# Where TensorE's loop is cut, and where tile 14's layer 1 stands around the last Gram

**Profile.** How to read it: one execution, slowest core, us unless ns; L and a number is a source line. 1 busy time by engine, 2 the same in 40 slices (tenths; PEclk the granted TensorE clock), 3 DMA queues, 4 the chain that set the end, 5 groups by cost and what they waited for, 6 DMA issues and landing times.

```text
span 384.2 us, 14837 instructions
## 1 busy us (share of the span) xinstructions
PE 348.0 (91%) x6476; PEld 324.9 (85%) x6476; DVE 232.8 (61%) x134; ACT 153.2 (40%) x393; POOL 261.6 (68%) x284
## 2 busy tenths in 40 slices
PE   1876794989999999999999999999999999998977
PEld 1765794978998899988999899988999889987866
DVE  5794968557880969446990868528891678702330
ACT  1686161244432454234532454224532544223613
POOL 6777777777777777777777777777777777771000
PEclk9999696999999999999999999999999999999999
DMA  7993297223332222323222223323222222210000
GB/s 168 254 224 77 66 266 208 69 66 79 70 79 63 66 72 72 74 59 75 68 76 62 68 69 75 75 55 71 72 71 66 62 53 56 55 54 18 3 3 2
DMA packets 23798, 31.10 MB, mean 81 GB/s; under 512 B 6706, under 2 KB 17858, under 8 KB 23772
## 3 DMA queue, kind: packets, MB, share of 16 engines
q0 software_dynamic: 8832, 18.11, 18.8%
q1 hardware_dynamic: 14908, 12.62, 13.3%
q10 hardware_dynamic: 32, 0.01, 0.0%
HBM read 30.70 MB, written 0.01 MB: 80 GB/s over the span
## 4 chain that ended last, share of the span: by engine, by line
PE 84%; issue 6%; DVE 4%; ACT 3%; DMA 1%; SPq 0%; ACTq 0%; DVEq 0%
PE psT L634 37%; PE psG L683 13%; PE psM L715 12%; PE psT L653 8%; PE psM L728 7%; PE psM L706 3%; DVE hot L535 3%; PE psM L736 2%; DMA raw<-tbl 1%; DVE low L550 1%; PE psM L696 1%; ACT psM L361 1%; ACT high L362 1%; ACT emb L399 1%; PE psT L715 0%
## 5 line engine op out<-in xcount | busy, mean ns | idle before, releaser
L328 POOL DMA_INDIRECT rows<-tbl,idx x272 | 256.9, 945 | 83.8 <-issue 79.8
L535 DVE TENSOR_TENSOR hot<-ids_here,psR 125x2048 fp32r<-125x2048 int16 (+1 forms) x70 | 169.2, 2451 | 14.2 <-PE psT L634 9.7
L561 DVE STREAM_TRANSPOSE gram<-psG 128x864 f32<-128x864 f32 (+1 forms) x32 | 43.3, 1437 | 114.1 <-PE psG L683 114.1
L634 PE MATMUL psT<-hot,high 125*128 125x256 f32 x596 | 88.6, 293 | 12.7 <-issue 5.2
L634 PEld LDWEIGHTS psT<-hot,high 125*128 125x128 f32 x596 | 77.4, 193 | 16.1 <-issue 11.4
L634 PE MATMUL psT<-hot,low 125*128 125x256 f32 x596 | 84.1, 285 | 0.0
L634 PEld LDWEIGHTS psT<-hot,low 125*128 125x128 f32 x596 | 77.5, 192 | 0.0
L389 ACT COPY emb<-psT 128x128 f32<-128x128 f32 x70 | 28.5, 408 | 107.3 <-PE psT L634 99.6
L683 PE MATMUL psG<-emb 128*27 128x27 f32 x4096 | 54.8, 194 | 8.5 <-issue 4.2
L683 PEld LDWEIGHTS psG<-emb 128*27 128x27 f32 x4096 | 45.0, 105 | 18.4 <-issue 12.5
L399 ACT COPY emb<-psT 128x512 f32<-128x512 f32 (+1 forms) x80 | 43.7, 559 | 18.9 <-PE psT L653 18.8
(11 more groups left out here) (38 smaller groups left out, 124.2 us busy)
## 6 DMA issues: line engine op xcount, KB each, us to landing
ids_here<-picks SPq DMA_DIRECT2D x70, 64.0 KB, 3.2
rows<-tbl,idx POOLq DMA_INDIRECT x272
raw<-tbl SPq DMA_DIRECT2D x6, 448.0 KB
raw<-tbl SPq DMA_DIRECT2D x3, 560.0 KB
rows<-dense SPq DMA_DIRECT2D x16, 64.0 KB
w1p<-w_pairs SPq DMA_DIRECT2D x1, 702.0 KB
gram<-w_dense SPq DMA_DIRECT2D x1, 512.0 KB, 8.3
w2s<-w SPq DMA_DIRECT2D x1, 512.0 KB
```

The lines of the kernel that those rows point to most:

```text
L328: pool.indirect_dma_start(out=rows[q][:, s, :], out_offset=None, in_=tables[f], in_offset=bass.IndirectOffsetOnAxis(ap=idx[:, tile, f:f + ...
L535: nc.vector.tensor_tensor(hot[k % HOTS][:, 0:ch, :], ids_here[k][0:KR, :].unsqueeze(1).broadcast_to([KR, ch, 2 * P]), psR[0:KR, row_at[ch] ...
L561: nc.vector.transpose(dst, src).then_inc(gram_turned, 1)
L634: last = nc.tensor.matmul(bank[:, 0:2, :], part, one, start=(m == 0), stop=(m == len(parts) - 1))
```

**Timings so far.**

| | before |
|---|---|
| time, median of 3 | 384.29 us (384.23 to 385.07) |
| profiled execution | 386.0 us, span 384.2 us, mean granted clock 0.982 |
| TensorE busy | 348.0 us, 91% |
| VectorE, ScalarE, GpSimd busy | 61%, 40%, 68% |
| chain that ended last | PE 84%, issue 6%, DVE 4%, ACT 3%, DMA 1% |
| Gram matmuls (L683) | 54.8 us in 4096, idle before them 8.5 us, 4.2 of it "issue" |
| instruction queue q8 | 19 packets, 0.31 MB |

**Reference program.**

```python
e = jnp.stack([tbl_0[ids[:, 0]], ..., tbl_25[ids[:, 25]]], axis=1)       # 2048 x 26 x 128
sd = jnp.einsum('bfd,bd->bf', e, dense)
ss = jnp.einsum('bfd,bgd->bfg', e, e)
z = jnp.concatenate([dense, sd, ss[:, iu, ju]], axis=1)                  # iu < ju
h = jnp.concatenate([z, dense], axis=1)                                  # 607 columns
h = jnp.maximum(h @ W_top1 + b_top1, 0.0)                                # 512
h = jnp.maximum(h @ W_top2 + b_top2, 0.0)                                # 256
y = h @ W_top3
```

**Patch.** TensorE's program alone is cut differently: the first step of pair 1 stands ahead of the loop, each pass of the loop holds the second step of a pair and the first step of the next, and the sequence for tile 15 follows the loop at once. In that sequence the five turns of tile 15 are spread over three stages instead of four, and the last Gram's first half, layer 1's dense part and half of its pair part for tile 14, the Gram's second half, and the other half of layer 1 follow one another. ScalarE's program follows the new stages. Every matmul of before is still there.

```diff
-LAST_STAGES = [[("turn", 0)], [("turn", 1), ("turn", 2)], [("turn", 3)], [("turn", 4)]]
+LAST_STAGES = [[("turn", 0), ("turn", 1)], [("turn", 2), ("turn", 3)], [("turn", 4)]]
...
             fill(final, 1, LAST_STAGES[2], False, False)
             take_features(final, 0)
-            fill(final, 1, LAST_STAGES[3], False, False)
             hidden1(final, 0)
...
-            def layer1_dense(pair, q, where=h1_whole):
+            def layer1_dense(pair, q, where=h1_whole, ms=range(M1)):
...
-                for m in range(M1):
+                for m in ms:
...
+            step(1, 0, True)
             with pe.Fori(1, PAIRS_OF_TILES - 1) as pair:
-                step(pair, 0, True)
                 step(pair, 1, True)
+                step(pair + 1, 0, True)
 
             final = PAIRS_OF_TILES - 1
-            step(final, 0, False)
             pass_on(final, 1, LAST_STAGES[0], False)
             layer2(final - 1, 1)
             pass_on(final, 1, LAST_STAGES[1], False)
             layer3(final - 1, 1)
             pass_on(final, 1, LAST_STAGES[2], False)
             turn_features(final, 0)
+            products(final, 1, 0)
             layer1_dense(final, 0)
             layer1(final, 0, range(0, M1 // 2), done=None)
-            pass_on(final, 1, LAST_STAGES[3], False)
+            products(final, 1, 1)
             layer1(final, 0, range(M1 // 2, M1))
-            products(final, 1, 0)
-            products(final, 1, 1)
             layer2(final, 0)
             layer1_dense(final, 1, h1_halves)
             turn_features(final, 1, psF_last)
```

**Predicted.** TensorE, busy 91% of the span, was taken to bound the kernel. Terms -1.6 - 1.4 - 1.0 + 0.3 = -3.7 us, a little kept back for pauses reappearing, gave 380.9 us, range 379.7 to 383.0.

**Effect.** New time over old: 1.127, so slower.

The changed kernel took 433.9 us (431.63 to 436.99) against 384.68 us (384.23 to 387.0, four executions of each): a ratio of 1.127, 95% interval 1.119 to 1.136. The profiled execution's span is 432.0 us; it was 384.2 us.

The account below looks back on a forecast made before the run.

Parts of the forecast that it names:

- The pauses behind the loop: Straight code behind the loop: TensorE pauses of 1.61, 1.80 and 0.82 us, read as instructions arriving late.
- Tile 14's Gram goes inside the loop: First Gram half of tile 14: its 1.61 us pause goes, as loop passes show no such pause over 0.2 us.
- The forecast of the worst case: Pauses move whole with the code, 1.6 us ahead of the loop, 0.82 behind the activations; ends near 386.0 us.
- The step copied ahead of the loop: Copy ahead of the loop: the same code ran without a pause in the loop's first pass.
- Of 1.80 us in the last Gram, 0.4 stay: Last tile's Gram: twenty slow matmuls between its halves let instructions arrive in some 2.3 us; 1.4 us off.
- Gram end to feature turn grows from 3.86 to 4.35 us: Tail: ScalarE's four activations, 1.14 us, no longer hide under the Gram; layer 2 waits and is paced, costing 0.5 us.
- The move of layer 1: Tail: six of layer 1's matmul pairs, 1.50 us, go behind the Gram; 1.5 - 0.5 = 1.0 us gained.
- A wait of 0.3 us for ScalarE's copy: Behind tile 15's last turn: the Gram now waits for ScalarE's copy, costing about 0.3 us.

**Why the prediction was wrong.**

The main cause of the measured outcome: the cut moved the loop of TensorE's program, which lay in seven instruction blocks of 256, to a place where it lies in eight, and then its code was fetched again at each of the five returns to its start. The instruction queue carried 64 packets instead of 19, nine more for each return; each return paused TensorE 4.62 to 5.01 us and each pass 1.92 to 2.73 us more, 37.9 us in all where the same stretch had 3.5, and TensorE's work in it took 16.4 us longer (273.69 us for 257.30), with the granted clock at 0.50 behind such a pause. Moving the loop back into seven blocks with 85 harmless instructions, which only wait on a semaphore that is already set, brought 433.9 down to 386.8 us, with no return above 0.42 us; moving the old loop, otherwise untouched, into an eighth block with 100 of them took 384.3 up to 405.6 us at the least (three of four executions 413.9 to 415.0). The rival, that the new order of the loop pauses by itself, falls with these two; of the 2 us by which 386.8 us is still above the kernel before, most is not accounted for.

- *The pauses behind the loop are instructions arriving late.* Right: they stand 769 and 256 instructions apart, and packets and pauses move with the code's place.
- *Tile 14's Gram goes inside the loop, "whose passes show no such pause", so 1.61 us come off.* This is the step that failed: inside the loop, the same Gram paused 2.47 us. That the loop had no long pauses was read as a property of loops; it was one of this loop's place. The same loop 100 instructions further on paused at three returns of five, 5.08 to 5.22 us. The trace was misread, too: at four of its five returns the loop before paused 0.42 or 0.43 us, more than the 0.2 that the step gives as the most. The number that told of it stood on the page: 19 packets for a program of 4,940 instructions, 19.3 blocks, means that the loop was fetched once and kept, and a cut that shifts the loop puts that at stake. The forecast of the worst case moved single pauses about (386 us) and had no price for losing the whole loop at each return.
- *The step copied ahead of the loop runs without a pause.* True in the changed kernel itself; with the loop back in seven blocks, by 100 or 85 added instructions, a pause of 1.17 or 1.21 us came to stand just there. Pauses belong to places in the code, not to steps.
- *Of 1.80 us in the last Gram, 0.4 stay.* None in the changed kernel, and none with the old loop kept and only the tail changed; 1.66 with 100 instructions added to the changed kernel, 5 matmuls short of the end of the Gram's first half, and 1.03 + 0.52 with 85. So what stays depends on where a block ends; that the slow matmuls between the halves hide it when they come first fits these pauses, but no run tried it by itself.
- *Gram end to feature turn grows from 3.86 to 4.35 us.* Mis-sized: from the Gram's end, 3.80 us became 4.94 (3.86 counts from the start of the next matmul, and so became 5.01), as layer 2 waits 0.52 us for the first activation and then takes 2.16 us. VectorE was done 1.7 us before the turn. The move of layer 1 is worth about 0.4 us (1.50 - 1.14), not 1.0.
- *A wait of 0.3 us for ScalarE's copy ahead of the last Gram.* About 0.1 us (412.75 to 412.84).

In the tail, from tile 15's first turn to the end, the sum was near, in part by luck: 2.1 us were expected to go, and 26.68 became 24.72 us, or 24.85 with the old loop kept. The pauses gave 0.4 us more than reckoned and the wait cost 0.2 less, while the move of layer 1 gave some 0.6 less. That gain of 2 us was hidden under 49.6 us lost in the loop.

**What to carry to other kernels.**

Before code is moved across a long loop, count the loop's instructions and the blocks that they touch from its new start; here a loop that lay in seven blocks was kept, and one in eight was fetched again at each return, or at three of five. Thirty instructions in front of the loop can decide it: 70 that only wait left the old loop in seven blocks, 100 did not. In a profile, compare the packets of the instruction queue with the length of the program, and look for "issue" time at the returns and a lowered clock behind it. A shift by instructions that do nothing, with one run on each side of the edge, tells place from order; such instructions cost time themselves where the engine does not wait anyway.

**What was not expected of the hardware.**

- A loop of 1,689 instructions in seven blocks returned with 0.20 to 0.43 us of idle time, and 19 packets served the whole program. The changed kernel's loop of 1,690 in eight (where it was, and 60 instructions further on) paused 4.45 to 5.27 us at every return, with nine packets more for each. The Trainium skill (Runtime: NRT & Kernel Launch, section Instruction fetch mechanics) says that a taken branch whose target lies outside the current two blocks (its "2-page window") has to fetch it first. The measurement differs: here returns over six blocks needed no fetch. That seven blocks were kept and eight were not agrees with the 128 KiB that the Trainium skill gives in the same section, if one of those eight blocks is the one fetched ahead.
- The old loop, moved 20 instructions into an eighth block, paused long at every other return only: 5.08, 0.45, 5.22, 0.45 and 5.09 us, with 46 packets, nine more for each long pause. The cause stays open.
- Instructions that only wait on a set semaphore are not free: at the start of the old program, 100 of them in place of 70 moved the first matmul from 8.66 to 11.88 us, 0.11 us for each (two waits).
